# Three tasks of TensorE's hand-written order change places in an attention and gate kernel on eight cores

## The chip, the cores and the metric

One Trainium2 chip (trn2), all 8 cores, each running the same program on data of its own; no core waits for another. The time is the device time of the slowest core in microseconds (us), the median of the runs of a kernel; fewer is better.

## The reference, cut to what matters

The input `x` is 8 batches of 256 rows of 128 values. With `xn` the normalised rows, the reference computes an attention of 16 heads of 8 values each, up to three rounds long, and a gate:

```python
def step(carry, i):                       # one round of attention, MAX_ITER = 3
    qp = qcur @ lq_w.T + lq_b;  kp = k_full @ lk_w.T + lk_b;  vp = v_full @ lv_w.T + lv_b
    sq = _ln(qp, lnc_w) * tscale;  sk = _ln(kp, lnd_w)
    scores = einsum('bhqd,bhkd->bhqk', sq, sk) * inv_sqrt_e      # then the window's mask
    out = softmax(scores) @ vp
    diff = mean(abs(iter_out - prev))     # decides if the rounds have converged
    qcur_n = where(upd, qcur + iter_out, qcur)
...
lr = xf @ m1                              # the gate: a low-rank mask picks one of 64 per block
mask_logits = einsum('bl,lxy->bxy', lr, m2) + mb
quant_mask = argmax(mask_logits, axis=-1)
res = relu(xf . w1[block, quant_mask]) . w2[block, quant_mask] + b2
...
s = attention(xn);  g = silu(res);  return x + s * g
```

## The kernel before

Each core holds one batch as its own (batch 0, whose result it writes) and works through the others as far as the mean change `diff` needs them. The fast path (function `straight`) supposes that the rounds run to their end with an open window and checks this at the end; a branch leads to a general program where it doesn't hold.

**Steps and groups.** The work is a list of 15 steps `(round, batch)`: (0, 0), (0, 1), (0, 2), (0, 3), (1, 0), (1, 1), (0, 4), (1, 2), (0, 5), (2, 0), (0, 6), (1, 3) to (1, 6). A step has 4 groups of 4 heads (2 for batch 6), 56 groups in all. Group `i` is on TensorE: the scores of 4 heads into a ring of six banks (`f_sc`), then the tasks of `EARLY[i]`, then the outputs of group `i - 2` (values times exponentials, into one of the two banks `f_pp`), then the tasks of `LATE[i]`. ScalarE turns the scores into exponentials, two instructions of 128 x 1024 a group. Step (1, 1) begins with group 20 and uses queries that come out of step (0, 1): GpSimd adds and norms them, TensorE turns them in task `q (1, 1)`, VectorE splits them into two 16-bit parts, and SyncE stores them to memory and loads them back spread over the partitions (`f_q_scr`, `f_kq_res`).

**Tasks and banks.** A task borrows the `f_pp` bank that the current step's outputs don't use; this spare bank changes hands two groups after a step's first group, so the tasks of groups 6 to 9, 10 to 13, 14 to 17, 18 to 21 and 22 to 25 each share one. In it they run strictly one after another: TensorE starts a task when VectorE has taken the one before out of the bank, and the first task of such a window when VectorE has copied the previous step's outputs out of it (`o_copied`). The first outputs of a step wait for the last task of the window before. In the code:

```python
                if before:
                    pe.wait_ge(*used(before[-1]))
                ...
                else:
                    pe.wait_ge(o_copied, window(slot))
...
                        pe.wait_ge(*used([t for t in ORDER if window(SLOT[t]) == s - 1][-1]))
```

The tasks spoken of here: `x` turns the own rows (two 128 x 128 transposes; VectorE copies them to `f_xn_t`, L2144); `lr` is the gate's first product (L2146 copies it to `f_lr_t`), read by `lg` in group 25; `p` projects one tile of 128 rows to keys, queries and values (VectorE takes it with L1976 and L1990); `kq` turns the keys and queries of a batch; `t` turns a step's outputs; `q` turns the next round's queries (L2729).

**Other engines.** Each runs its own loop over the same groups in program order. VectorE takes the tasks of a group in their order, and the copy of a finished step's outputs (L2071) comes first in the groups 6, 10, 14, 18, 22. Three pieces hang on the place of `x`: VectorE's variance of the own rows comes 5 groups ahead of it, ScalarE's guess of their roots 3 ahead, GpSimd's norm of the rows 2 ahead (L2455). Statistics of the last rows (`row_stats(3)`, L1924 to L1936) stand in VectorE's group 8. ScalarE guesses roots for keys and queries behind the exponentials of given groups.

Of the kernel before, what the change touches and what calls it, by code (L numbers as in the profile page):

```python
# [104 lines left out]
for _, b_ in STEPS:  # L105
# [25 lines left out]


EARLY = {2: [("p", 7)], 3: [("pick", 1)], 4: [("kq", 2)], 7: [("kq", 3)], 8: [("t", 0)], 12: [("t", 1)],
         13: [("p", 9)], 16: [("q", (1, 1))], 25: [("lg", 0)], 28: [("p", 12)], 29: [("p", 13)], 37: [("m", 0)],
         41: [("m", 1)], 43: [("q", (1, 5))], 47: [("a", 0)]}
LATE = {5: [("pick", 2)], 6: [("b", 0)], 9: [("x", 0)], 10: [("p", 8)], 11: [("q", (1, 0))], 14: [("t", 2)],
# [6 lines left out]
TASKS = {i: EARLY.get(i, []) + LATE.get(i, []) for i in sorted({*EARLY, *LATE})}  # L143
SLOT = {task: i for i, tasks in TASKS.items() for task in tasks}
# [1375 lines left out]
def straight(nc, flag, x, x_t, x_rows, layers, mixes, pick, cols, rows, m2, ident_bf, first_hit, out):  # L1520
    sems, found = [], []
    ctx = ExitStack()
    with ctx:
# [1113 lines left out]
        def _(pe):  # L2637
# [183 lines left out]
            def outputs(i):  # L2821

                s, u, x_ = GROUPED[i]
                r, b = STEPS[s]
                pe.wait_ge(exp_done, 2 * i + 2)
                if i == FIRST[s]:
                    if s == 0:
                        pe.wait_ge(pj_later, 1)
                        pe.wait_ge(row_made, 2)
                        pe.wait_ge(units_set, 1)  # L2830
                    else:
                        pe.wait_ge(*used([t for t in ORDER if window(SLOT[t]) == s - 1][-1]))
                    if r == 0:
                        wait_values(pe, b)
                for k in range(QT):
                    for h in range(GH):
                        e = e_sb[:, (2 * i + h // UNIT) % EUNITS, (h % UNIT) * QT * T + k * T:(h % UNIT) * QT * T + (k + 1) * T]
                        n = QT * b + k
                        low = 2 * VA * (GH * (2 * u + x_) + h) + VA * (1 - x_)
                        wide_ = VA * (1 + x_)  # L2840
                        last = mm(pp[2 * VA * h:2 * VA * h + wide_, s % 2, u * T:(u + 1) * T],
                                  v_sb[:, n, low:low + wide_], e,
                                  start=x_ == 1 and k == 0, stop=x_ == 0 and k == QT - 1)
                last.then_inc(pv_done, 1)
# [28 lines left out]
            for i in range(NG):  # L2873
# [9 lines left out]
                if i >= LAG:  # L2883
                    outputs(i - LAG)
                for task in LATE.get(i, []):
                    do(task)
# [140 lines left out]
```

## Time and profile before

| what | value |
|---|---|
| median of 3 runs | 156.0 us (155.74, 156.0, 157.19) |
| the profiled execution's own time | 156.69 us |
| its span, slowest core (core 0) | 155.0 us; the cores lie between 152.8 and 155.0 |
| TensorE's granted clock | 0.984 to 0.987 of full speed on all cores |
| busy: TensorE, ScalarE, VectorE, GpSimd | 84%, 79%, 59%, 48% of the span |

The profile is one execution on the slowest core. Times are counted from the first instruction of the span. PE is TensorE (PEld its weight loads), DVE VectorE, ACT ScalarE, POOL GpSimd, SP SyncE. In a timeline a row is one instruction or several alike in a row (x2), with its start, its duration, and in brackets the engine's idle time before it and what ended that.

### The profile page before, as it was taken

To read this page: it belongs to the slowest core of one execution; us is meant where nothing else is said; L and a number is where in the kernel's file an instruction comes from. 1 tells how busy PE (TensorE), PEld (TensorE's weight loads), DVE (VectorE), ACT (ScalarE), POOL (GpSimd) and SP (SyncE) were. 2 spreads that over 40 slices of the span, in tenths; PEclk is the share of its full clock that TensorE was granted. 3 is DMA by queue.
4 is the path that set the end of the run, shared out by engine and by line. 5 is a ranking of instruction groups with operands and counts; after the bars stand their busy time and mean duration, and the time that the engine had idled before them with its cause. 6 is when DMAs were issued, how large, how long until landed. Compare 5 with 4: busy or idle time off the path is not lost.

```text
span 155.0 us, 4260 instructions; the slowest of 8 cores (152.8 to 155.0 us)
## 1 busy us (share of the span) xinstructions
PE 130.4 (84%) x1632; PEld 61.8 (40%) x1632; DVE 91.1 (59%) x236; ACT 123.2 (79%) x175; POOL 74.9 (48%) x181
## 2 busy tenths in 40 slices
PE   7778989988967998879798999798688999998820
PEld 7653553434423333434234343444343344443310
DVE  6659967564776764634666476654634645347540
ACT  3246779998889799979999799897799899999400
POOL 2841668866544688346495578634305134101100
PEclk9999999999999999999999999999999999999995
DMA  4389614523631402344132242433440220220100
GB/s 136 96 183 292 205 38 151 118 76 103 204 110 47 119 3 68 72 151 121 38 102 63 87 127 72 134 107 107 135 119 23 68 72 0 68 71 1 38 0 17
DMA packets 22713, 14.48 MB, mean 93 GB/s; under 512 B 1693, under 2 KB 21725, under 8 KB 22686
## 3 DMA queue, kind: packets, MB, share of 16 engines
q1 hardware_dynamic: 22398, 13.87, 31.9%
q8 instruction: 14, 0.23, 0.7%
q10 hardware_dynamic: 288, 0.28, 0.7%
q14 instruction: 13, 0.11, 0.3%
HBM read 8.64 MB, written 5.51 MB: 91 GB/s over the span
## 4 chain that ended last, share of the span: by engine, by line
PE 46%; DVE 17%; DMA 15%; ACT 10%; issue 5%; SPq 1%; POOL 1%; ACTq 0%; DVEq 0%; POOLq 0%
PE f_pp L2639 29%; PE f_sc L2639 9%; ACT f_e_sb L2620 7%; PE f_pp L2735 4%; DMA f_k_scr<-f_kq_parts 4%; DMA f_q_scr<-f_q_parts 3%; DMA f_kq_res<-f_q_scr 3%; DMA f_layer_s<-in_layers 3%; DMA f_kq_res<-f_k_scr 2%; PE f_pp L2729 2%; DVE f_qk L1976 2%; DVE f_stat L1924 1%; PE f_pp L2690 1%; DVE f_xt L2182 1%; DVE f_rden L2083 1%
## 5 line engine op out<-in xcount | busy, mean ns | idle before, releaser
L2620 ACT ACTIVATE f_e_sb<-f_sc 128x1024 f32<-128x1024 f32 x112 | 106.5, 1025 | 10.8 <-PE f_sc L2639 10.1
L2639 PE MATMUL f_pp<-f_e_sb,f_v_sb 128*32 128x256 f32 (+1 forms) x896 | 59.4, 383 | 3.1 <-issue 2.2
L2639 PEld LDWEIGHTS f_pp<-f_e_sb,f_v_sb 128*32 128x32 f32 (+1 forms) x896 | 22.4, 102 | 27.9 <-ACT f_e_sb L2620 9.3
L2639 PE MATMUL f_sc<-f_kq_res 32*128 32x256 f16 x448 | 22.3, 272 | 3.8 <-DMA f_kq_res<-f_k_scr 1.4
L2639 PEld LDWEIGHTS f_sc<-f_kq_res 32*128 32x128 f16 x448 | 6.8, 92 | 21.8 <-issue 11.4
L2083 DVE RECIPROCAL f_rden<-f_pp 128x32 f32<-128x32 f32 (+1 forms) x15 | 5.2, 344 | 14.1 <-PE f_pp L2735 14.1
L2426 POOL TENSOR_TENSOR f_qk<-f_qk,f_kept 128x128 f32<-128x128 f32 (+1 forms) x16 | 6.6, 436 | 12.4 <-DVE f_kept L2098 12.1
L2071 DVE COPY f_o_t<-f_pp 128x512 f32<-128x512 f32 (+1 forms) x15 | 9.8, 650 | 3.0 <-PE f_pp L2639 2.9
L2469 POOL TENSOR_TENSOR f_d_new<-f_o_new,f_kept 128x256 f32<-128x256 f32 x5 | 3.6, 729 | 15.3 <-DVE f_o_new L2088 15.3
L2735 PE MATMUL f_pp<-f_mix_s,f_o_t 128*128 128x128 f32 x56 | 9.3, 286 | 1.9 <-DVE f_q_parts L2063 0.6
L2639 PE MATMUL f_pp<-f_w_all,f_xt 128*128 128x512 f32 x16 | 9.0, 644 | 0.6 <-DVE f_o_new L2088 0.6
L2735 PEld LDWEIGHTS f_pp<-f_mix_s,f_o_t 128*128 128x128 f32 x56 | 5.8, 140 | 8.1 <-issue 2.9
L1976 DVE SCALAR_TENSOR_TENSOR f_qk<-f_pp,f_y,f_bias 128x256 f32<-128x256 f32 x8 | 3.9, 484 | 7.8 <-PE f_pp L2639 7.6
L2044 DVE CAST f_kq_parts<-f_pp 128x512 f16<-128x512 f32 x6 | 4.2, 692 | 5.9 <-PE f_pp L2690 5.9
L2373 POOL TENSOR_SCALAR f_hvu<-f_varu 128x32 f32<-128x32 f32 x8 | 1.7, 217 | 11.7 <-DVE f_varu L2051 11.4
L2639 PE MATMUL f_sc<-f_w_all,f_xt 128*128 128x512 f32 x12 | 6.1, 628 | 1.5 <-DVE f_w_all L1971 0.9
L2355 POOL TENSOR_TENSOR f_sq<-f_qk 128x512 f32<-128x512 f32 x5 | 5.2, 1039 | 3.7 <-DVE f_v_sb L1990 3.6
L2364 POOL TENSOR_TENSOR f_qk<-f_qk,f_wkd 128x256 f32<-128x256 f32 x7 | 5.1, 728 | 1.5 <-DVE f_q_n L1714 1.1
L2405 POOL TENSOR_TENSOR f_qk<-f_qk,f_bias 128x256 f32<-128x256 f32 (+1 forms) x8 | 5.7, 716 | 0.0
L2431 POOL TENSOR_TENSOR f_squ<-f_qk 128x256 f32<-128x256 f32 x8 | 4.9, 612 | 0.6
L2088 DVE TENSOR_TENSOR f_kept<-f_pp,f_rden 128x480 f32<-128x480 f32 (+1 forms) x8 | 5.0, 626 | 0.3
L2061 DVE CAST f_q_parts<-f_pp 128x256 f16<-128x256 f32 x8 | 3.4, 421 | 2.7 <-PE f_pp L2729 2.7
(193 smaller groups left out, 195.1 us busy)
## 6 DMA issues: line engine op xcount, KB each, us to landing
f_kq_res<-f_q_scr SPq DMA_DIRECT2D x12, 256.0 KB, 3.0
f_q_scr<-f_q_parts SPq DMA_DIRECT2D x16, 128.0 KB, 2.0
f_q_scr<-f_kq_parts SPq DMA_DIRECT2D x12, 128.0 KB, 2.4
f_k_scr<-f_kq_parts SPq DMA_DIRECT2D x6, 256.0 KB, 3.8
f_kq_res<-f_k_scr SPq DMA_DIRECT2D x4, 256.0 KB, 3.2
f_row_s<-in_rows SPq DMA_DIRECT2D x1, 608.0 KB
f_xt<-in_x_t SPq DMA_DIRECT2D x1, 384.0 KB, 7.3
f_x_sb<-in_x_rows SPq DMA_DIRECT2D x1, 384.0 KB, 7.9
```

Source lines behind the costliest of these rows:

```text
L1976: return dve.scalar_tensor_tensor(qk[:, :, t, :], pj[:, 0:2 * D].rearrange("p (a d) -> p a d", a=2), y12[:, t:t + 1], bias[:, 0:2 * D].rea ...
L2071: dve.tensor_copy(o_t[:, s % 2, some], pp[:, s % 2, some]).then_inc(o_copied, 1)
L2083: steps.done(dve.reciprocal(over, slots[:, :, :, VA - 1]))
L2088: return dve.tensor_tensor(to, slots[:, :, :, 0:count], over.unsqueeze(3).to_broadcast([P, QT, heads, count]), ALU.mult)
L2355: pool.tensor_tensor(sq[:, b % 2], both, both, ALU.mult).then_inc(squared, 1)
L2364: steps.done(pool.tensor_tensor(keys, keys, wkd[:, :].unsqueeze(1).to_broadcast([P, QT * H, HD]), ALU.mult))
L2405: steps.done(pool.tensor_tensor(qc[:, tiles, some], qc[:, tiles, some], by.to_broadcast([P, QT, HALVES[b] * D // 2]), ALU.add))
L2426: last = pool.tensor_tensor(changed[:, :, :, x_], changed[:, :, :, x_], by[:, :, :, x_, :, HD:], ALU.add)
L2431: pool.tensor_tensor(squ[:, n % 2], qc[:, tiles, :], qc[:, tiles, :], ALU.mult).then_inc(u_squared, 1)
L2620: act.activation(e_sb[:, n % EUNITS, :].rearrange("p (a x) -> p a x", a=UNIT), sc[:, ring(UNIT * n):ring(UNIT * n) + UNIT, :], ACT.Exp, sc ...
L2639: return pe.matmul(out_, l, r, start=start, stop=stop)
L2735: last = pe.transpose(bank[:, (2 * q + u) * P:(2 * q + u + 1) * P], o_t[:, i % 2, u * T + q * P:u * T + (q + 1) * P], id_s)
```

## The change

In the two tables that place tasks among the groups, `x` moves from group 9 to group 13 (behind the outputs, after `p 9`), `lr` from 17 to 21, and `p 10` from the end of group 15 to group 17, ahead of the outputs and behind `q (1, 1)` of group 16. Where code asks for the place of `x`, this moves along: the own variance on VectorE from group 4 to 8, the guess on ScalarE from 6 to 10, the norm on GpSimd from 7 to 11. No instruction is added, removed or altered.

```diff
 EARLY = {2: [("p", 7)], 3: [("pick", 1)], 4: [("kq", 2)], 7: [("kq", 3)], 8: [("t", 0)], 12: [("t", 1)],
-         13: [("p", 9)], 16: [("q", (1, 1))], 25: [("lg", 0)], 28: [("p", 12)], 29: [("p", 13)], 37: [("m", 0)],
+         13: [("p", 9)], 16: [("q", (1, 1))], 17: [("p", 10)], 25: [("lg", 0)], 28: [("p", 12)], 29: [("p", 13)], 37: [("m", 0)],
          41: [("m", 1)], 43: [("q", (1, 5))], 47: [("a", 0)]}
-LATE = {5: [("pick", 2)], 6: [("b", 0)], 9: [("x", 0)], 10: [("p", 8)], 11: [("q", (1, 0))], 14: [("t", 2)],
-        15: [("p", 10)], 17: [("lr", 0)], 18: [("kq", 4)], 19: [("t", 3)], 20: [("p", 11)], 22: [("t", 4)],
+LATE = {5: [("pick", 2)], 6: [("b", 0)], 10: [("p", 8)], 13: [("x", 0)], 11: [("q", (1, 0))], 14: [("t", 2)],
+        21: [("lr", 0)], 18: [("kq", 4)], 19: [("t", 3)], 20: [("p", 11)], 22: [("t", 4)],
         23: [("q", (1, 2))], 26: [("kq", 5)], 27: [("t", 5)], 30: [("t", 6)], 31: [("q", (2, 0))], 32: [("lg", 1)],
```

## Rows read from the trace of the kernel before

**Rows 1.** Part 1 of the page: busy time, share of the span, instructions by engine.

```profile
PE 130.4 (84%) x1632; PEld 61.8 (40%) x1632; DVE 91.1 (59%) x236; ACT 123.2 (79%) x175; POOL 74.9 (48%) x181
```

**Rows 2.** Part 4 of the page: the chain of waits, share of the span by engine.

```profile
PE 46%; DVE 17%; DMA 15%; ACT 10%; issue 5%; SPq 1%; POOL 1%; ACTq 0%; DVEq 0%; POOLq 0%
```

**Rows 3.** Part 5 of the page, the exponentials: busy us, mean ns | idle before, releaser.

```profile
L2620 ACT ACTIVATE f_e_sb<-f_sc 128x1024 f32<-128x1024 f32 x112 | 106.5, 1025 | 10.8 <-PE f_sc L2639 10.1
```

**Rows 4.** Timeline, 42 to 48 us: start us, us, engine, line, operation, [idle before <-releaser].

```profile
42.19 0.44 PE L2744 MATMUL f_pp<-f_mix_s,f_xn 128*128 128x128 f32 x2
...
43.19 0.66 DVE L1936 TENSOR_SCALAR f_v<-f_mv 128x6 f32<-128x6 f32 x1
43.77 0.41 DVE L2144 COPY f_xn_t<-f_pp 128x256 f32<-128x256 f32 x1
...
44.28 1.07 PE L2639 MATMUL f_pp<-f_e_sb,f_v_sb 128*32 128x256 f32 x16 [1.32 <-issue]
44.43 0.68 DVE L2071 COPY f_o_t<-f_pp 128x512 f32<-128x512 f32 x1
...
45.28 1.12 PE L2639 MATMUL f_pp<-f_w_all,f_xt 128*128 128x512 f32 x2
...
47.18 0.58 POOL L1714 TENSOR_TENSOR f_q_n<-f_qk,f_yyu 128x224 f32<-128x224 f32 x1
...
47.90 0.41 PE L2729 MATMUL f_pp<-f_mix_s,f_q_n 128*128 128x128 f32 x2 [0.17 <-POOL f_q_n L1714]
```

**Rows 5.** Timeline, 52 to 56 us.

```profile
52.84 0.46 DVE L1990 TENSOR_SCALAR f_v_sb<-f_pp,f_y 128x240 f32<-128x240 f32 x1
...
53.24 0.40 PE L2639 MATMUL f_sc<-f_kq_res 32*128 32x256 f16 x8
...
53.57 1.07 PE L2639 MATMUL f_pp<-f_e_sb,f_v_sb 128*32 128x256 f32 x16
53.68 1.94 ACT L2620 ACTIVATE f_e_sb<-f_sc 128x1024 f32<-128x1024 f32 x2 [0.43 <-PE f_sc L2639]
...
54.57 0.66 PE L2735 MATMUL f_pp<-f_mix_s,f_o_t 128*128 128x128 f32 x4
...
55.99 1.01 ACT L2620 ACTIVATE f_e_sb<-f_sc 128x1024 f32<-128x1024 f32 x1
```

**Rows 6.** Timeline, 57 to 63 us.

```profile
57.63 0.57 POOL L1714 TENSOR_TENSOR f_q_n<-f_qk,f_yyu 128x224 f32<-128x224 f32 x1
...
58.62 0.44 PE L2729 MATMUL f_pp<-f_mix_s,f_q_n 128*128 128x128 f32 x2 [0.69 <-DVE f_v_sb L1990]
...
59.99 0.40 PE L2639 MATMUL f_sc<-f_kq_res 32*128 32x256 f16 x8
...
61.31 0.65 PE L2639 MATMUL f_pp<-f_xn_t,f_row_s 128*64 128x256 f32 x2
...
61.99 0.42 DVE L2146 COPY f_lr_t<-f_pp 64x256 f32<-64x256 f32 x1 [1.44 <-PE f_pp L2639]
...
62.55 1.07 PE L2639 MATMUL f_pp<-f_e_sb,f_v_sb 128*32 128x256 f32 x16 [0.27 <-DVE f_lr_t L2146]
```

**Rows 7.** Timeline, 67 to 73 us.

```profile
67.30 0.40 PE L2639 MATMUL f_sc<-f_kq_res 32*128 32x256 f16 x8 [0.92 <-DMA f_kq_res<-f_q_scr]
...
70.12 5.61 ACT L2620 ACTIVATE f_e_sb<-f_sc 128x1024 f32<-128x1024 f32 x6 [0.45 <-PE f_sc L2639]
...
71.19 0.40 PE L2639 MATMUL f_sc<-f_kq_res 32*128 32x256 f16 x8
...
72.52 0.66 PE L2735 MATMUL f_pp<-f_mix_s,f_o_t 128*128 128x128 f32 x4
```

**Rows 8.** Chain of waits in order of time: the load of the turned queries (1, 1).

```profile
62.38 4.88 DMA f_kq_res<-f_q_scr
```

**Rows 9.** Part 6 of the page: DMA issues, KB each, median us to landing.

```profile
f_kq_res<-f_q_scr SPq DMA_DIRECT2D x12, 256.0 KB, 3.0
```

**Rows 10.** Timeline, POOL, 37.7 to 39.3 us: the own rows normed.

```profile
37.73 1.61 POOL L2455 TENSOR_SCALAR f_xn<-f_x_sb,f_mv,f_y 128x128 f32<-128x128 f32 x2
```

## The prediction

> **What bounds the kernel now.** I read the busy time first [rows 1]: TensorE works 130.4 us and ScalarE 123.2 of a span of 155.0, so neither is far from being the limit. The chain of waits [rows 2] gives TensorE 46%, VectorE 17%, DMA 15% and ScalarE 10%: the limit changes hands from group to group. The exponentials [rows 3] show how: 112 of them, 106.5 us, and 10.1 us of ScalarE's idle time ends with scores from TensorE. A group is one stretch of scores (0.33 us from its start to the next instruction, 53.24 to 53.57 [rows 5]), one stretch of outputs (1.00, 53.57 to 54.57), and what stands between. Two exponentials take (5.61 - 1.03)/5 x 2 = 1.83 us [rows 3, 7]. So a group with under about 0.5 us of tasks is ScalarE's, one with more is TensorE's. Scores of group i may start when the first exponential of group i - 1 is done (70.12 to 71.19, so 1.07 later [rows 7]) and the next exponential starts 0.44 after them (53.24 to 53.68 [rows 5]).
>
> I then walked the timeline over the groups in which anything moves, 9 to 25, and asked of each wait what would end last. The reader is to see four places. **Group 10** [rows 4]: outputs of step 2 begin at 44.28 after 1.32 idle, because the copy of the turned own rows (43.77 + 0.41) stands on VectorE behind the statistics of the last rows (L1936 from 43.19). **Group 11** [rows 4]: the queries (1, 0) turn at 47.90 because GpSimd finished them at 47.18 + 0.58. **Group 16** [rows 6]: the queries (1, 1) turn at 58.62 after 0.69 idle, released by the values of projected tile 10; GpSimd had them ready at 57.63 + 0.57 = 58.20. **Group 20** [rows 7]: its scores wait 0.92 for the load of those queries, which took 4.88 us from 62.38 [rows 8].
>
> **The change part by part.** No instruction is added or removed; TensorE keeps its sum. What matters is which wait follows.
>
> *Own rows out of group 9.* Their turn costs TensorE 0.37 (0.44 recorded, overlap 0.07 [rows 4]), and the copy's 0.41 goes from VectorE, where the 0.2 us of the moved own variance comes in. The outputs of group 10 can then start near 42.8, not 44.28. But the projected tile 8 behind them has to wait for the copy of step 1's outputs, 44.43 + 0.68 = 45.11 [rows 4], and that copy stands behind the same statistics. It moves up by about 0.2, tile 8 from 45.28 to 45.1, and then the queries (1, 0) still wait for GpSimd, whose guess and norm do not move: 47.90 again. The stall of 1.32 is given back in two other waits. ScalarE gets the own rows' two small guesses behind group 10 (about 0.4); with 11's scores 0.2 earlier, this costs 0.1 to 0.2, and group 13, where ScalarE is idle for 0.7, absorbs it. Worth: 0; bounds -0.2 to +0.2. GpSimd's norm of the own rows (1.61 for its two long instructions [rows 10], about 2.8 with the small ones) now starts at 47.8 and ends near 50.6; it has to be followed by a 0.7 us bias before an addition that waits for VectorE until 51.5. 51.3 against 51.5: hidden, by 0.2. If that cover is gone, the queries (1, 1) come as much later.
>
> *Own rows into group 13.* They follow tile 9 in the same bank, so they wait until VectorE is done with it: 52.84 + 0.46 = 53.30 [rows 5]. TensorE would else begin the scores of 14 at 53.24. Turned from 53.35 to 53.71: scores of 14 at 53.71, **+0.47**; a bound below is the turn alone, +0.37. VectorE's copy runs from 53.82 to 54.23, and the outputs of step 3 (53.57) now wait for it: 54.30; the tile of step 2 turns at 55.29 instead of 54.57 [rows 5], scores of 15 at 55.88. ScalarE has no idle time from 14 to 16, so its exponential of 15 (55.99 [rows 5]) goes to 56.45, **+0.46**, and so do the guess for the queries (1, 1) and GpSimd's end, 58.20 to 58.66 [rows 6].
>
> *Tile 10 out of group 15.* TensorE gains a pitch of 1.06 (1.12 recorded with the same overlap [rows 4]). It can't use all: scores of 16 wait for ScalarE, 56.45 + 1.1 = 57.6, and the queries (1, 1), no longer behind tile 10, turn 0.14 after GpSimd (as 47.76 to 47.90 [rows 4]), at 58.80, not 58.62. Scores of 17 at 58.80 + 1.37 = 60.17 instead of 59.99: **+0.18**. So the queries leave 0.2 late, though the change puts them first.
>
> *Tile 10 into group 17, first task out.* Tile 10 waits until VectorE has split the queries, which ends under the scores of 17 (60.17 + 0.33), runs 60.50 to 61.56, outputs follow, scores of 18 at 62.56. Before they stood at 61.31 + 0.58 = 61.89 [rows 6], the task's pitch being 0.58 (0.65 less the overlap). **+0.67**. Then something comes back: outputs of step 4 had waited 0.27 to 0.33 for the copy of that task (61.99 + 0.42, start 62.55 [rows 6]); the values of tile 10 are done at 60.50 + 2.1 = 62.6, under the scores of 18, so they start at 62.89. Scores of 19: **+0.33**.
>
> *Group 20.* The load goes out 0.15 later and, at its own 4.88 [rows 8], lands 0.15 later; that is more than 0.92 of cover over the +0.33, so scores of 20 start at 67.45: **+0.15**. On a core whose load isn't waited for it stays +0.33.
>
> *First task into group 21.* TensorE is done with group 21 at 67.30 + 0.33 + 1.00 + 1.06 + 0.33 + 1.00 = 71.02 before; 71.02 + 0.15 + 0.58, scores of 22 at 71.74, not 71.19 [rows 7]; the exponential of 22 moves from 70.12 + 1.83 = 71.95 to 72.17. The outputs of step 5 follow at 71.52 before; now they wait for the copy, which begins 0.68 after the task (61.31 to 61.99 [rows 6]) and takes 0.42: 71.16 + 1.10 + 0.1 = 72.36, +0.84. The turn of step 4 goes from 72.52 to 73.36, scores of 23 to 73.95, and ScalarE, which had slack of 0.2 there, starts 23 at 74.38 instead of 70.12 + 4 x 0.915 = 73.78. **+0.6**. From there groups 23 to 25 run on ScalarE, with no idle time in which it could be made good, and what follows is unchanged and moves along.
>
> **Sum.** +0.47 - 0.29 + 0.49 - 0.34 - 0.18 + 0.48 = **+0.63 us** on the core that waits in group 20, +0.8 on the others, which end 1 to 2 us earlier. The profiled execution took 156.69 for its span of 155.0, so it would be 157.3; the median of the three runs is 0.7 below it, so I forecast 156.0 + 0.65 = 156.7 us. With the bounds above (±0.2 in group 10, 0.1 in 13, 0.2 of GpSimd's cover) 156.3 to 157.2.
>
> **The Trainium skill on the load.** The load of 256 KB took 4.88 us [rows 8] where the median of twelve such is 3.0 [rows 9]. The Trainium skill's page "DMA: Bandwidth & Descriptors", section "Anatomy of one DMA — SWDGE (gpsimd) path", gives about 2.0 us fixed and bytes over 436 GB/s beyond it, which would be an estimate of 2.6 us; by that nothing would wait in group 20 in either kernel. The row disagrees, and the sum above goes by the row.
>
> **Rivals.** *The stall in group 20 goes* (what the page's rule would do). If the load, put out at another moment, takes its median 3.0 [rows 9], it lands near 65.5, long before the scores need it at 67.30 - 0.92 + 0.33 = 66.7. The slowest core then has 67.30 to 66.7 = -0.6 there, and +0.48 follows in 21: -0.1, 155.9. Against it: it leaves just 0.15 later than before, with the same stores around it. If the own rows' turn also cost nothing in 13, another 0.3 goes: 155.6. Chance 0.15. This is what remains of a gain; over 1% is 1.56 us, which no row holds, unless the later load waits fall away too: 0.05.
>
> *The load is caught by the stores of keys and queries 4*, which go out 3.3 us behind it. The core then waits for both. It is dear as soon as the load is not done when those stores are issued (near 66.0): its last packets would share the engines with them, and with 2 us more, it lands at 69.4, so +0.6 + 2.0: 158.6, slower. For it: a load of 4.88 already ends after their issue. Against: the distance between the two grows by 0.2. Chance 0.10.
>
> *The change does not do what it says*, in that every wait is covered elsewhere and TensorE's unchanged sum decides: 156.0, chance 0.10. My forecast has 0.60.
>
> **How the numbers follow.** Range: the forecast's own 156.3 to 157.2, down to the case without the stall (155.6), up by half of the dear load: 155.6 to 157.7, which leaves out the 0.05 of a real gain, most of the dear load's 0.10 and little else. Within 1% of 156.0 (154.4 to 157.6; about what a measurement of this kernel can tell from no change) lie the forecast, the first and the third rival: 0.84. Slower by over 1%: the dear load and a little of the forecast's upper end, 0.11. Faster by over 1%: 0.05.
>
> **What the profile after would show.** Outputs of group 10 free of their 1.3 idle, but tile 8 at 45.1 and the queries (1, 0) at 47.9; the own rows' turn at 53.35 released by the values of tile 9, and the scores behind it near 53.7; the queries (1, 1) near 58.8, released by GpSimd, not VectorE; a wait of the outputs in group 22 for the copy L2146; the exponentials of 23 some 0.6 late. I am wrong if GpSimd has the queries (1, 1) ready at 58.2 in spite of the later guess, or if TensorE has room for the task in 21. Then the time is below 156.0; if VectorE's variances for the keys of 4 and 5 come too late for ScalarE, which has 0.1 us to spare in both, it is above 157.

## The result and the profile after

The changed kernel takes 157.55 us (median of 22 runs, 156.37 to 158.84); the kernel before takes 156.68 (22 runs beside them, 155.74 to 158.04). The ratio is 1.0044, 95% interval 1.0023 to 1.0065, so the change costs 0.69 us (0.0044 x 156.68; by the interval 0.36 to 1.02), which is under 1%. Runs in which one half of the chip was slower as a whole, or that took over 1.5% more than the fastest of their kernel, are left out of all ratios (five of 13 of the kernel with all four edits), and where the profiled run is one of these (own rows alone, `lr` in 24, both, all four edits), costs and gains are read from cores without a wait for a load and with the clock at its level.

The page of the changed kernel (slowest core, 0): busy time, granted TensorE clock over 40 slices, the chain of waits, and the exponentials.

```profile
PE 133.0 (85%) x1632; PEld 63.1 (40%) x1632; DVE 91.1 (58%) x236; ACT 123.2 (79%) x175; POOL 75.0 (48%) x181
...
PEclk9999999999999599999999999999999999999995
...
PE 54%; DVE 14%; DMA 13%; ACT 9%; issue 4%; SPq 2%; POOL 1%; DVEq 0%; POOLq 0%; ACTq 0%
...
L2620 ACT ACTIVATE f_e_sb<-f_sc 128x1024 f32<-128x1024 f32 x112 | 106.6, 1024 | 11.4 <-PE f_sc L2639 11.1
```

Against [rows 1 to 3], ScalarE does the same work and waits 1.0 us longer for scores (11.1, was 10.1). TensorE has the same 1632 instructions, yet is busy 2.6 us longer, and the chain holds 8 points more of it: one slice, the 5 in the clock's row, ran at half clock. That is core 0 alone; on the other seven TensorE is busy 130.2 to 131.2 us (130.8 to 131.5 before). The spans by core (us, granted clock):

```profile
core 0: 156.4 us, clock 0.979
core 1: 154.5 us, clock 0.989
```

So the slowest core is the wrong one for reading the change. I take core 1, on which no load is waited for before group 40 and the clock keeps its level until the last 10 us, and set it against core 0 of before, whose rows stand above. The two profiles don't start together; the first exponential, far ahead of anything that moves, gives the offset. Core 0 of before:

```profile
22.11 1.94 ACT L2620 ACTIVATE f_e_sb<-f_sc 128x1024 f32<-128x1024 f32 x2 [1.09 <-PE f_sc L2639]
```

Core 1 of after:

```profile
22.32 1.94 ACT L2620 ACTIVATE f_e_sb<-f_sc 128x1024 f32<-128x1024 f32 x2 [1.09 <-PE f_sc L2639]
```

Take 0.21 us off each start of core 1. The timeline of core 1 (start, duration, engine, operation, idle time before and its releaser), groups 10 and 11:

```profile
43.01 1.07 PE L2639 MATMUL f_pp<-f_e_sb,f_v_sb 128*32 128x256 f32 x16
...
44.39 0.68 DVE L2071 COPY f_o_t<-f_pp 128x512 f32<-128x512 f32 x1
...
45.12 1.12 PE L2639 MATMUL f_pp<-f_w_all,f_xt 128*128 128x512 f32 x2 [1.04 <-DVE f_o_t L2071]
...
47.40 0.57 POOL L1714 TENSOR_TENSOR f_q_n<-f_qk,f_yyu 128x224 f32<-128x224 f32 x1
...
48.12 0.41 PE L2729 MATMUL f_pp<-f_mix_s,f_q_n 128*128 128x128 f32 x2 [0.56 <-POOL f_q_n L1714]
```

The idle 1.32 us ahead of the outputs [rows 4] is gone: they start at 43.01 - 0.21 = 42.80, not 44.28. It comes back as 1.04 ahead of tile 8 and 0.56 ahead of the queries (1, 0), which turn at 47.91 (48.12 - 0.21), as before (47.90). Groups 13 to 15:

```profile
53.06 0.46 DVE L1990 TENSOR_SCALAR f_v_sb<-f_pp,f_y 128x240 f32<-128x240 f32 x1
...
53.58 0.44 PE L2744 MATMUL f_pp<-f_mix_s,f_xn 128*128 128x128 f32 x2
...
53.95 0.40 PE L2639 MATMUL f_sc<-f_kq_res 32*128 32x256 f16 x8
...
54.58 1.07 PE L2639 MATMUL f_pp<-f_e_sb,f_v_sb 128*32 128x256 f32 x16 [0.23 <-issue]
...
55.58 0.66 PE L2735 MATMUL f_pp<-f_mix_s,f_o_t 128*128 128x128 f32 x4
...
56.17 0.40 PE L2639 MATMUL f_sc<-f_kq_res 32*128 32x256 f16 x8
```

The own rows turn right behind the values of tile 9, the scores of 14 start at 53.74 against 53.24 [rows 5], and the outputs then wait for VectorE's copy of the turned rows. Groups 16 to 18:

```profile
58.26 0.57 POOL L1714 TENSOR_TENSOR f_q_n<-f_qk,f_yyu 128x224 f32<-128x224 f32 x1
...
58.97 0.41 PE L2729 MATMUL f_pp<-f_mix_s,f_q_n 128*128 128x128 f32 x2 [0.73 <-POOL f_q_n L1714]
...
60.31 0.40 PE L2639 MATMUL f_sc<-f_kq_res 32*128 32x256 f16 x8
60.64 1.12 PE L2639 MATMUL f_pp<-f_w_all,f_xt 128*128 128x512 f32 x2
...
62.69 0.40 PE L2639 MATMUL f_sc<-f_kq_res 32*128 32x256 f16 x8
```

The releaser of the queries (1, 1) has changed from VectorE to GpSimd, and they turn at 58.76, not 58.62 [rows 6], although nothing stands ahead of them any more. Groups 21 to 23:

```profile
70.47 0.65 PE L2639 MATMUL f_pp<-f_xn_t,f_row_s 128*64 128x256 f32 x2
...
71.16 0.42 DVE L2146 COPY f_lr_t<-f_pp 64x256 f32<-64x256 f32 x1 [0.96 <-PE f_pp L2639]
71.72 1.07 PE L2639 MATMUL f_pp<-f_e_sb,f_v_sb 128*32 128x256 f32 x16 [0.27 <-DVE f_lr_t L2146]
...
73.31 0.40 PE L2639 MATMUL f_sc<-f_kq_res 32*128 32x256 f16 x8
73.74 1.94 ACT L2620 ACTIVATE f_e_sb<-f_sc 128x1024 f32<-128x1024 f32 x2 [0.32 <-PE f_sc L2639]
```

The wait for the gate's copy that stood in group 18 [rows 6] stands in group 22 now, with the same 0.27, and behind it ScalarE waits 0.32 for the scores of 23.

Done for every group and core, this gives a table of shifts (minus is earlier): start in the changed kernel less start in the kernel before (its core 1, which waits for no load in group 20), both counted from the core's first exponential. Seven cores agree within 0.04 us up to group 19.

| start of | forecast | measured | | start of | forecast | measured |
|---|---|---|---|---|---|---|
| scores 11 | -0.2 | -0.37 | | scores 18 | +0.67 | +0.59 |
| scores 14 | +0.47 | +0.50 | | scores 19 | +0.33 | +0.25 |
| scores 15 | +0.72 | +0.81 | | exponential 22 | +0.40 | +0.32 |
| exponential 15 | +0.46 | +0.50 | | scores 23 | +1.02 | +0.97 |
| queries (1, 1) | +0.18 | +0.14 | | exponential 23 | +0.78 | +0.76 |
| scores 17 | +0.18 | +0.11 | | groups 26 to 39 | +0.8 | +0.74 |

(From group 22 on the forecast's own numbers were for a core that waits in group 20; on the others they are 0.33 - 0.15 = 0.18 larger, as put here.)

What isn't in this table is the waits for loads, and those differ from core to core. In group 20 of before, five cores wait 0.5 to 1.0 us for the queries (1, 1) (cores 0, 2, 3, 6 and 7, by shift 0.99, 0.56, 0.72, 0.70, 0.55); of after, cores 2 and 6 only, by 0.42 and 0.20. In group 40, six of the eight cores of after (all but 4 and 5) wait for the keys of batch 6 for so long that they fall back behind those two, by 0.3 to 1.1. At the end of the work the eight cores stand, on the scale of the table, at a mean of 0.63 before (2.01, 0, 0.18, 1.12, 0.25, -0.34, 0.78, 1.05) and 1.25 after (2.61, 1.14, 1.85, 1.43, 0.35, 0.36, 1.55, 0.72): +0.62.

### The profile page after: what moved, and what is told of

The parts are those of the page before. It is cut to its first block, busy times and chain, and to the rows that moved or that the text cites. A ratio compares the mean times of both kernels' runs of the same rounds, so it can differ in the third digit from the quotient of the medians.

```text
span 156.4 us, 4260 instructions; the slowest of 8 cores (153.5 to 156.4 us)
## 1 busy us (share of the span) xinstructions
PE 133.0 (85%) x1632; PEld 63.1 (40%) x1632; DVE 91.1 (58%) x236; ACT 123.2 (79%) x175; POOL 75.0 (48%) x181
## 4 chain that ended last, share of the span: by engine, by line
PE 54%; DVE 14%; DMA 13%; ACT 9%; issue 4%; SPq 2%; POOL 1%; DVEq 0%; POOLq 0%; ACTq 0%
PE f_pp L2639 35%; PE f_sc L2639 10%; DMA f_k_scr<-f_kq_parts 6%; ACT f_e_sb L2620 6%; DMA f_kq_res<-f_k_scr 5%; PE f_pp L2735 4%; DMA f_q_scr<-f_q_parts 2%; PE f_pp L2690 2%; SPq L1804 1%; DVE f_kq_parts L2044 1%; DVE f_kq_parts L2046 1%; PE f_pp L2729 1%; DVE f_qk L1976 1%; DVE f_xt L2182 1%; DVE f_rden L2083 1%
## 5 line engine op out<-in xcount | busy, mean ns | idle before, releaser
L2620 ACT ACTIVATE f_e_sb<-f_sc 128x1024 f32<-128x1024 f32 x112 | 106.6, 1024 | 11.4 <-PE f_sc L2639 11.1
L2639 PE MATMUL f_pp<-f_e_sb,f_v_sb 128*32 128x256 f32 (+1 forms) x896 | 60.1, 387 | 2.0 <-issue 1.1
L2639 PE MATMUL f_pp<-f_w_all,f_xt 128*128 128x512 f32 x16 | 9.7, 688 | 1.7 <-DVE f_o_t L2071 1.0
L2373 POOL TENSOR_SCALAR f_hvu<-f_varu 128x32 f32<-128x32 f32 x8 | 1.7, 217 | 10.1 <-DVE f_varu L2051 9.9
L2639 PE MATMUL f_pp<-f_ones 128*128 128x128 f32 x20 | 4.6, 429 | 1.0 <-POOL f_ones L2288 1.0
L2729 PE MATMUL f_pp<-f_mix_s,f_q_n 128*128 128x128 f32 x16 | 3.4, 297 | 2.1 <-POOL f_q_n L1714 1.3
```

The lines of the kernel that those rows point to most:

```text
L2620: act.activation(e_sb[:, n % EUNITS, :].rearrange("p (a x) -> p a x", a=UNIT), sc[:, ring(UNIT * n):ring(UNIT * n) + UNIT, :], ACT.Exp, sc ...
L2639: return pe.matmul(out_, l, r, start=start, stop=stop)
L2729: last = pe.transpose(bank[:, q * P:(q + 1) * P], q_n[:, m % 2, q, :], id_s)
```

## The experiments

Ten kernels ran, in three groups, each beside its own runs of the kernel before (medians 157.28, 157.19 and 157.21 us), so I compare ratios and not microseconds. The second reading is the shift of each group on the cores that wait for no load, counted as in the table: such cores mostly agree within 0.03 us, where the interval of a ratio is 0.5 to 0.7 us to either side.

**The own rows alone.** Kernel before, with only `x` moved.

```diff
-LATE = {5: [("pick", 2)], 6: [("b", 0)], 9: [("x", 0)], 10: [("p", 8)], 11: [("q", (1, 0))], 14: [("t", 2)],
+LATE = {5: [("pick", 2)], 6: [("b", 0)], 10: [("p", 8)], 13: [("x", 0)], 11: [("q", (1, 0))], 14: [("t", 2)],
```

> The kernel before with only the own rows' turn moved from group 9 to 13; tile 10 stays in 15, the first task in 17. My theory (the turn lands in a stretch that TensorE already limits, and its old place gives nothing back because of VectorE's statistics and GpSimd's norm): scores of 14 +0.5 us, of 15 +0.8, and with tile 10 still in group 15 nothing is given back, so the queries (1, 1) turn 0.75 late and all cores end +0.7 to +0.8. Rival (the old place of the turn was the expensive one, 1.32 us idle in group 10, and its release counts): -0.5 or better against before. Rival (only the first task in 21 costs): 0.

Measured: ratio 1.0103 (1.0071 to 1.0135). Shifts: scores 14 +0.50, 15 +0.80, and +0.80 in every group from 16 to 39. Nothing is given back in group 16, since tile 10 stands ahead of the queries there. Core 1 (its first exponential at 22.73, so take 0.62 off):

```profile
58.67 0.57 POOL L1714 TENSOR_TENSOR f_q_n<-f_qk,f_yyu 128x224 f32<-128x224 f32 x1
...
60.05 0.44 PE L2729 MATMUL f_pp<-f_mix_s,f_q_n 128*128 128x128 f32 x2 [0.69 <-DVE f_v_sb L1990]
```

GpSimd is late by 58.05 - 57.63 = 0.42, but it is VectorE's values of tile 10 that release the turn, at 59.43, +0.81. The shift is what was expected. The ratio is more than it (1.6 us against 0.80): four cores wait 0.5 to 1.05 us in group 20 on top, and core 4 ends 5.15 late after a long wait in group 40 and a fall of its clock. The run that was profiled is itself one left out of the ratio, so how much of the ratio such waits make, I can't tell.

**The own rows put back.** Changed kernel with `x` in 9 again: tile 10 and the gate's task moved alone.

```diff
-LATE = {5: [("pick", 2)], 6: [("b", 0)], 10: [("p", 8)], 13: [("x", 0)], 11: [("q", (1, 0))], 14: [("t", 2)],
+LATE = {5: [("pick", 2)], 6: [("b", 0)], 9: [("x", 0)], 10: [("p", 8)], 11: [("q", (1, 0))], 14: [("t", 2)],
```

> The changed kernel with the own rows' turn back in group 9; tile 10 stays in 17 and the first task in 21. My theory: the queries (1, 1) turn at 0.3 before their old time, scores of 17 -0.3, of 19 -0.1; the first task in 21 then costs its 0.5: +0.2 on a core whose load is waited for in group 20, +0.35 on the others, against before; 0.4 to 0.5 less than the changed kernel. Rival (the turn's new place costs nothing, the first task in 21 and tile 10 in 17 make the whole difference): as slow as the changed kernel, +0.7.

Measured: ratio 1.0033 (0.9994 to 1.0072). Shifts: scores 16 -0.38, 17 -0.28, 18 +0.20, 19 -0.14; exponential 23 +0.38, settled +0.36. Core 0 (first exponential at 22.44; take 0.33 off):

```profile
58.00 0.57 POOL L1714 TENSOR_TENSOR f_q_n<-f_qk,f_yyu 128x224 f32<-128x224 f32 x1
...
58.72 0.41 PE L2729 MATMUL f_pp<-f_mix_s,f_q_n 128*128 128x128 f32 x2 [0.82 <-POOL f_q_n L1714]
```

Without the own rows in group 13 the queries do leave earlier, at 58.39 against 58.62, as tile 10's move can give: 0.23, no more, since GpSimd is next. Settled +0.36 is the difference to the full change: 0.74 - 0.36 = 0.38 is what the own rows cost.

**The gate's task in 24.** Changed kernel with `lr` in group 24 instead of 21, where its copy has no outputs of the step behind it in the bank.

```diff
-        21: [("lr", 0)], 18: [("kq", 4)], 19: [("t", 3)], 20: [("p", 11)], 22: [("t", 4)],
-        23: [("q", (1, 2))], 26: [("kq", 5)], 27: [("t", 5)], 30: [("t", 6)], 31: [("q", (2, 0))], 32: [("lg", 1)],
+        18: [("kq", 4)], 19: [("t", 3)], 20: [("p", 11)], 22: [("t", 4)],
+        23: [("q", (1, 2))], 24: [("lr", 0)], 26: [("kq", 5)], 27: [("t", 5)], 30: [("t", 6)], 31: [("q", (2, 0))], 32: [("lg", 1)],
```

> The changed kernel with the first task of the gate in group 24 (no task stands there) in place of 21. My theory: group 21 to 23 lose the +0.5 that the task and the wait for its copy cost ScalarE, and in 24 TensorE has the room (its scores of 25 wait for ScalarE): +0.15 to +0.3 against before, 0.5 less than the changed kernel. Rival (the cost lies all in groups 13 to 18, and what 21 shows is made good later): as slow as the changed kernel.

Measured: ratio 1.0003 (0.9961 to 1.0046). The shifts are the changed kernel's to group 19 (+0.25) and stay at +0.24 to group 39: the whole second part of the loss, 0.74 - 0.24 = 0.50 us, is the place of `lr`. In core 1, where it now stands, TensorE still has to wait for ScalarE behind it, so the task's pitch (the 0.58 us from its start to the next instruction's) is hidden:

```profile
75.16 0.65 PE L2639 MATMUL f_pp<-f_xn_t,f_row_s 128*64 128x256 f32 x2
76.08 0.40 PE L2639 MATMUL f_sc<-f_kq_res 32*128 32x256 f16 x8 [0.27 <-ACT f_e_sb L2620]
```

**Both.** Kernel before with `p 10` in 17 and `lr` in 24, `x` left in 9 (the two diffs above, on the changed kernel).

> The kernel before with tile 10 in group 17 behind the queries (1, 1) and the first task in 24; the own rows' turn stays in group 9. My theory: what is good in the change is left alone: queries (1, 1) 0.28 earlier, scores of 19 -0.13, -0.28 on a core that waits for the load in group 20: -0.1 to -0.3 against before. Rival (tile 10 in 17 costs there what it gives in 15): 0 or slower.

Measured: ratio 0.9985 (0.9943 to 1.0027), shift -0.15 from group 19 on, as expected. The gain is real in the timeline and too small for the ratio.

**The gate's task in 21 alone.** Kernel before, with only `lr` moved from 17 to 21.

```diff
-        15: [("p", 10)], 17: [("lr", 0)], 18: [("kq", 4)], 19: [("t", 3)], 20: [("p", 11)], 22: [("t", 4)],
+        15: [("p", 10)], 18: [("kq", 4)], 19: [("t", 3)], 20: [("p", 11)], 21: [("lr", 0)], 22: [("t", 4)],
```

> The kernel before with only the first task moved, from group 17 to 21. My theory: group 17 is then without a task and ScalarE sets its pace: scores of 18 -0.4 us, of 19 -0.6 at most; on a core whose load is not waited for in group 20 this stays until 21, where the task and the wait for its copy take 0.5 back: -0.1 to 0.0; on a core that waits for the load in 20 nothing of the -0.5 is left: +0.5. Rival (the task costs nothing in 21, ScalarE's slack covers it): -0.5 on the cores without the wait.

Measured: ratio 0.9960 (0.9922 to 0.9998). Shifts: scores 18 -0.38, exponential 19 -0.51, and from group 23 on -0.01 on core 1, where TensorE waits 0.15 us for the load in group 20 but ScalarE's exponentials lose nothing by it: group 17 gains 0.51 and group 22 takes it back. The other seven fall back by 0.15 to 0.75 us behind the same load, which did not get earlier (issued 40.25 us behind the first exponential in the mean, 40.27 before), and stand at +0.13 to +0.74 ahead of group 40. So it gains nothing that the timeline could show; the ratio is a little better than that, and I can't say from what.

These five take the change apart. On an undisturbed core (no wait for a load before group 40, clock at its level): own rows 0.38 (0.80 when tile 10 stands ahead of the queries), tile 10 -0.15, gate's task 0.50, together 0.73 of the 0.74.

**What held group 10 in the first place.** The prediction put the blame on VectorE's statistics of the last rows. Here their sums are moved two groups up, in the kernel before.

```diff
+                if i == 6:
+                    dve.wait_ge(x_in[3], 16)
+                    row_sums(range(8, SNT))
...
                 if i == 8:
-                    row_stats(3)
+                    row_variances(3)
```

> The kernel before with VectorE's six sums of the last rows (1.25 us of the 2.4 of statistics) taken from group 8 to group 6, where VectorE waits 1.7 us for a task. My theory says that these statistics, and not the own rows' turn, hold group 10: tile 8 goes from 45.28 to about 44.3, the queries (1, 0) from 47.90 to 47.2, and unless the load of keys 3 is late in group 12, -0.4 to -0.7 us from group 13 on. Rival (the place of the turn holds it, or GpSimd's norm whatever VectorE does): 0.

Measured: ratio 0.9939 (0.9899 to 0.9979). Shifts: exponential 10 -0.76, scores 11 -1.02, settled -0.76, a little over what was expected. Core 0 (first exponential at 22.26; take 0.15 off; the lines of this kernel stand 3 further down from there):

```profile
42.05 0.18 DVE L1936 TENSOR_SCALAR f_v<-f_mv 128x6 f32<-128x6 f32 x1
...
43.27 0.21 ACT L2524 ACTIVATE f_l<-f_v 128x6 f32<-128x6 f32 x1
...
44.41 1.13 PE L2642 MATMUL f_pp<-f_w_all,f_xt 128*128 128x512 f32 x2
...
47.29 0.41 PE L2732 MATMUL f_pp<-f_mix_s,f_q_n 128*128 128x128 f32 x2 [0.44 <-POOL f_q_n L1714]
```

Tile 8 starts at 44.26 (45.28 before) and the queries (1, 0) turn at 47.14 (47.90). This is what moving the own rows could not do, and the way leads through ScalarE. It guesses the roots of the last rows ahead of the exponentials of group 10, and in the kernel before (core 0) it waits for their statistics; GpSimd then waits for the guess of the queries' roots, which comes behind the first of these exponentials:

```profile
43.89 0.21 ACT L2521 ACTIVATE f_l<-f_v 128x6 f32<-128x6 f32 x1 [0.65 <-DVE f_v L1936]
...
45.80 0.24 POOL L1727 TENSOR_TENSOR f_ntu<-f_yyu 128x32 f32<-128x32 f32 x1 [0.98 <-ACT f_yyu L2523]
```

In the changed kernel (core 1) the wait for L1936 is the same, 0.66, and GpSimd's L1727 starts at 45.81, although VectorE's variance for these queries (L2051) came 0.25 earlier. With the early sums ScalarE has no such wait, and L1727 starts at 45.04. But group 12 has a limit behind it, the load of keys 3: six of the eight cores wait there, core 6 until +1.07, and its clock fell then.

**The keys of batch 6.** The wait in group 40 is not the change's, yet it blurs every time here. SyncE goes through its program in order: in the kernel before it waits until the queries (1, 3) are stored before it stores the keys of 6, which lie ready by then. Moved ahead:

```diff
-            def first_set(b):
-                s = AT[0, b]
+            def first_stores(b):
                 sp.wait_ge(kq_taken, b)
                 store_queries(q_scr[b], kq_parts[:, b % 2, 1], qf_stored[b])
                 store_keys(b)
+
+            def first_set(b):
+                s = AT[0, b]
+                if b != 6:
+                    first_stores(b)
                 sp.wait_ge(qf_stored[b], 32)
...
                 store_queries(q_scr[SB + n], q_parts[:, n % 2, :, :], q_stored[n])
+                if u == (1, 3):
+                    first_stores(6)
                 sp.wait_ge(q_stored[n], 32)
```

> The kernel before with SyncE storing the keys and queries of batch 6 ahead of its wait for the load of the queries (1, 3) and not behind it. No compute moves. My theory: the wait of group 40, 0 to 1.2 us a core in the profile before and up to 4 in later ones, is this queue's; it shrinks to nothing on most cores: -0.1 to -1.2 a core, ratio 0.993 to 0.998 since the slowest of eight counts. Rival (the waits come from transfers that are slow wherever they stand): the same waits as before, ratio 1.0.

Measured: ratio 0.9917 (0.9885 to 0.9949), the most that one edit gave. SyncE's queue around it, before (core 0):

```profile
101.95 0.36 SPq L1808 DMA_DIRECT2D f_kq_res<-f_q_scr  x1
102.37 1.01 SPq L1804 DMA_DIRECT2D f_q_scr<-f_kq_parts  x2
103.41 0.59 SPq L1799 DMA_DIRECT2D f_k_scr<-f_kq_parts  x1
...
108.93 0.36 SPq L1808 DMA_DIRECT2D f_kq_res<-f_k_scr  x1
```

And in this kernel (core 0):

```profile
101.62 0.87 SPq L1804 DMA_DIRECT2D f_q_scr<-f_kq_parts  x2
102.54 0.53 SPq L1799 DMA_DIRECT2D f_k_scr<-f_kq_parts  x1
103.18 1.40 SPq L1808 DMA_DIRECT2D f_kq_res<-f_q_scr  x2
105.19 0.36 SPq L1808 DMA_DIRECT2D f_kq_res<-f_k_scr  x1
```

Counted from the first exponentials (22.11 and 22.37), the stores go out 1.0 us earlier, but the load of the keys 4.0 us. The place in the queue gives only 1.1 of the 4.0: the store of the keys (L1799), issued 1.1 us earlier, landed 2.63 us after its issue, where it had taken 5.50 beside the load of the queries (1, 3). On all eight cores it took 2.6 to 4.4 us (3.9 to 5.7 before). The loads, now close together, took longer instead, those of the keys 3.3 to 4.7 us (2.8 to 3.8 before). That the store was slow because it ran beside that load is the obvious reading, but it was not tried apart. No core waits in group 40 any more; against core 1 of before, on which TensorE idled 0.29 there, all eight gain 0.36 across the group.

**The change without that wait.** The changed kernel with the same edit.

> The changed kernel with the stores of batch 6 ahead of the load of the queries (1, 3): the change measured again with the wait of group 40 out of the way. My theory: its cost is in groups 13 to 23 and has nothing to do with that wait, so a core stands 0.75 us behind the same core of the kernel with only the stores moved, and the ratio to before is 0.003 to 0.006 above that kernel's 0.9917. Rival (the change's loss came from what the waits in 40 made of it): the same time as that kernel.

Measured: ratio 0.9946 (0.9913 to 0.9979), against 0.9917 for the edit alone: a quotient of 1.0029, some 0.46 us, which the two intervals (0.003 each way) don't set apart from nothing. All eight cores are alike within 0.05 us in every group: +0.25 in 19 to 21, +0.74 in 26, +0.35 after 40, which is 0.74 behind the undisturbed cores of the edit alone (-0.39). This is the cleanest view of the change, and it is the shift that shows it. No core waits in group 20 here, where four of eight do in the kernel with the edit alone (0.24, 0.44, 0.68 and 1.32).

**Towards a better kernel.** All four useful edits together, and then without the early sums.

> Tile 10 in 17, the first task in 24, the own rows' turn in 9, the sums early and the stores of batch 6 ahead, all in one. If they add: -0.15, -0.4 to -0.7 and -0.3 to -1.0: ratio 0.988 to 0.995. If the loads of groups 12 and 20 stay where they were and the compute comes earlier, they take the gain as waits: ratio 0.995 to 1.0.

Measured: ratio 0.9898 (0.9852 to 0.9943). Undisturbed cores gain 0.92 by group 19 and 1.31 after 40, but cores 4 and 7 wait for keys 3 in group 12, run into a lower clock, and end at +1.30 and +1.53.

> Tile 10 in 17, the first task in 24, the own rows' turn in 9 and the stores of batch 6 ahead; the sums of the last rows back in group 8. In the kernel with all four, group 12 waits for keys 3 on most cores and TensorE's clock fell behind it on two. If that eats what the early sums give, this kernel is as fast or faster (ratio 0.988 to 0.991); if the early sums' 0.75 us holds on the slowest core, it is 0.5 us slower, ratio 0.992 to 0.994.

Measured: 155.36 us (155.11 to 155.76, 6 runs), ratio 0.9895 (0.9859 to 0.9931), shifts -0.15 by group 19 and -0.55 after 40. The chain of waits on its page:

```profile
PE 47%; DVE 17%; ACT 14%; DMA 8%; issue 6%; POOL 4%; ACTq 0%; SPq 0%; DVEq 0%; POOLq 0%
```

DMA's share of the chain is 8%, from 15 [rows 2]. It beats both kernels: `p 10` in 17, `lr` in 24, `x` in 9, and the keys of batch 6 stored early. It is not told apart from the one with the sums (0.9898), nor from the keys of 6 alone (0.9917); 0.76 us more on an undisturbed core buy nothing if two cores then fall into a wait.

## Why the prediction came out as it did

The forecast was 156.7 us, +0.65 on the median; the runs gave +0.69 by the ratio (157.55 in microseconds, since the kernel before stood at 156.68 over 22 runs and not at the 156.0 of three). The mechanism was right in groups 10 to 18 and 21 to 23; the term for the load in group 20 was not, and that the total still came out within 0.04 us is partly luck, as the interval alone is 0.33 us wide to either side.

**Group 10, worth nothing.** Held. Outputs at 42.80 as forecast, the queries (1, 0) at 47.91. Tile 8 came up more than I had it, 44.91 and not 45.1: VectorE lost its copy of the own rows, 0.41, and took in only a small variance. It bought nothing, as GpSimd was next, and GpSimd waited for ScalarE, which stood behind the same statistics by a way of its own that the prediction does not name; the 0.11 us that ScalarE's guess costs in group 11 were gone by group 12. That the statistics held group 10 is shown by the early sums: -0.76.

**GpSimd's norm hidden by 0.2.** Held: in the changed kernel the addition that follows it still waits for VectorE, 0.44 us.

**Own rows in 13, +0.47 and +0.46.** Held: +0.50 at the scores of 14, +0.50 at the exponential of 15, and GpSimd's end of the queries 58.62 against 58.66. Shown by moving them alone (+0.50, with 0.80 in the end) and by putting them back (scores 14 at +0.02).

**Tile 10, -0.29, and "the queries leave 0.2 late, though the change puts them first".** Held: released by GpSimd, 58.76 against 58.80. With the own rows back they left 0.23 early, so it is the own rows that spend this gain.

**Group 17, +0.49 and -0.34.** Held, 0.08 too large: +0.59 at 18 and +0.25 at 19, not +0.67 and +0.33. The 0.08 were there at the scores of 17 already: the turn came 0.04 sooner than forecast and the scores 1.34 behind it, not 1.37.

**The first task in 21, +0.48.** Held: from +0.25 to +0.74 is 0.49. The 0.50 us by which `lr` in 24 is better, and the 0.51 that `lr` alone in 21 gained and gave back, are the same number from two sides.

**Group 20, "+0.15: the load goes out 0.15 later and, at its own 4.88, lands 0.15 later".** This step failed. I took one core's 0.92 us of wait, and its load of 4.88 us, for a property of the kernel. The eight cores of before took 3.15 to 4.88 us for that load (4.12 in the mean), those of after 2.87 to 4.41 (3.47). On core 0 the wait was gone in the profile of after (2.87 us, on a core that by then ran 2 us late); two others waited, 0.42 and 0.20. Three kernels are the same up to group 20 (the changed one, with `lr` in 24, with the keys of 6 early): of their 24 cores five wait, 0.12 us in the mean. In the kernel before and in that with only the keys of 6 early it is nine of 16, 0.39 in the mean. The load itself took 3.45 us in the mean of the 24 and 4.01 of the 16, and 2.8 to 5.2 us from core to core. So the first rival, the stall that goes, came true in part: the load took about 3.0 us on some cores, though far more on others of the same kernel. The changed kernel has 0.25 - 0.14 = 0.11 us more cover for this load, which is less than the 0.27 between the mean waits; if the rest is chance or the later moment of the load, the runs don't settle. The result was near my sum all the same, and that was luck: I had taken 0.18 off the 0.8 for group 20 on one core, and the waits of all eight cores, in 20 and 40, took 0.12 off the 0.74 in their mean.

**What I left out.** I did not look at group 40, where six cores of after fall back, nor at the clock. Both belong to the slowest core more than the change does: 2.61 us at its end, of which 0.74 is the change.

**The rule weighed.** In group 20, 14 of the 40 cores spoken of under "Group 20" wait for the load, and it took no core less than 2.76 us. The Trainium skill's page "DMA: Bandwidth & Descriptors", section "Anatomy of one DMA — SWDGE (gpsimd) path", gives for DMAs on that path about 2.0 us and the bytes over 436 GB/s; taken over to this load of SyncE's, that was an estimate of 2.6 us, and so of no wait in either kernel: the trace disagrees.

**The other rivals.** The load caught by the stores of keys 4 (158.6) did not happen: none of those 24 cores waits more than 1.0 us in group 20, and none of their loads took longer than 4.95 us. "Nothing changes" fell by the shifts, +0.74 on the cores that wait for no load, and by a ratio whose interval leaves out 1.

## What to carry to other kernels

In a shared bank, ask of each task what stands behind it when it is moved: the gate's, in 24 with nothing urgent behind it, cost nothing, and the same task ahead of a step's outputs cost 0.50 us. A stall that ends with a small instruction on a busy engine can be the front one of several, as in group 10; find the one that feeds the end of the row (here the statistics that ScalarE waits for, not the copy) before moving work about. And compare kernels core by core from a common instruction, on the cores without a wait for a load: this told 0.15 us where the times of 12 runs do not tell 0.5.

## What the runs showed of the hardware that I had not expected

**A wait for a load can cost more than itself.** Core 0 of the changed kernel, timeline from group 12 on:

```profile
49.69 0.40 PE L2639 MATMUL f_sc<-f_kq_res 32*128 32x256 f16 x8 [0.96 <-DMA f_kq_res<-f_k_scr]
...
50.60 1.79 PE L2639 MATMUL f_pp<-f_e_sb,f_v_sb 128*32 128x256 f32 x16
...
52.86 1.78 PE L2639 MATMUL f_pp<-f_w_all,f_xt 128*128 128x512 f32 x2
```

And its stretches of 2 us (busy time of TensorE, its weight loads, VectorE, ScalarE, GpSimd, then the granted clock, the DMA share and GB/s):

```profile
48.00:50.00 2.00, 0.72 (x10) 0.32 (x10) 0.85 (x2) 1.20 (x2) 1.64 (x6) 1.00 0.04 13
50.00:52.00 2.00, 2.00 (x24) 1.01 (x20) 1.22 (x3) 1.88 (x2) 1.57 (x3) 0.70 0.44 131
52.00:54.00 2.00, 2.00 (x14) 0.64 (x10) 0.18 (x1) 1.09 (x3) 1.48 (x3) 0.50 0.04 11
```

The scores of 12 wait 0.96 for the keys of 3; in the 2 us from 48 on TensorE is busy 0.72 (core 1, without the wait: 1.24, and its clock stays at 1.00). Then the granted clock is 0.5, the 1.2 GHz level of the two, and outputs take 1.79 instead of 1.07. The wait shifted the core by 1.05 us, the clock by another 2.40 - 1.05 - 0.50 = 0.85 by group 14. The Trainium skill's page "TensorE: Matmul & The Clock Gate", in Part 1: The HAM clock gate (the "warmup" mystery), "What's actually happening", says that the array's clock is set by how busy TensorE has been of late; the trace agrees in that the fall stands behind a stretch with less work, and shows the price. The same was seen in group 40: core 4 of the kernel with `lr` in 24:

```profile
112.92 0.40 PE L2639 MATMUL f_sc<-f_kq_res 32*128 32x256 f16 x8 [2.15 <-DMA f_kq_res<-f_k_scr]
113.25 1.93 PE L2639 MATMUL f_pp<-f_e_sb,f_v_sb 128*32 128x256 f32 x16
```

It goes from +0.26 in group 39 to +3.28 after 40. In the ten experiments and the changed kernel, no core fell between the first groups and the last 10 us without such a wait in front. The reverse doesn't hold: cores 2 and 5 of the kernel with the own rows alone waited longer than 1.5 us in group 40 and kept their clock, and so did core 3 of the kernel before, which waits 0.77 in group 12. That storing the keys of 6 early is worth more in the ratio (1.3 us) than in the shift (0.36) may have to do with this, but the waits alone can do much of it: between the two profiles, neither of which has such a fall, the slowest core's end moves from 2.01 to 0.97.

**A small VectorE instruction that ends with GpSimd's.** The variance L1936 took 0.66 us in the kernel before [rows 4], while GpSimd had this addition under way:

```profile
43.11 0.72 POOL L2411 TENSOR_TENSOR f_d_new<-f_kept,f_bias 128x256 f32<-128x256 f32 x1
```

It ends at 43.85, GpSimd's at 43.83, and on the other seven cores too it takes 0.66 to 0.67 and ends 0.02 to 0.03 behind. In the kernel with early sums it took 0.18, at 42.05, beside another pair of additions (L2429, 41.74 to 42.61), the first of which ended at 42.20, again 0.03 ahead of it. The Trainium skill's page "SBUF — State Buffer", section "SBUF: two separate sides", says that the two engines share a pair of ports as an exclusive lock, for some kinds of VectorE instruction; the ends agree with that; no run moves the one addition alone, so the cause is not shown. At most 0.66 - 0.18 = 0.48 us of the 1.32 in group 10 were this, and of the 0.76 that the early sums gave.
